# Single table rows fetched by SP: three whole pairs instead of two and a half, addressed by byte offsets

### What does this kernel compute?

```python
def forward(dense_x, sparse_idx, emb_tables, bot, top):       # idx (2048, 26, 4), tables (26, 12500, 64)
    x = dense_x
    for W, b in bot:                                           # 13 -> 512 -> 256 -> 64
        x = relu(x @ W.T + b)
    E = vmap(lambda tab, ix: tab[ix].sum(axis=1), in_axes=(0, 1), out_axes=1)(emb_tables, sparse_idx)
    Tcat = concatenate([x[:, None, :], E], axis=1)             # 27 vectors per sample
    Z = einsum('bim,bjm->bij', Tcat, Tcat)
    li, lj = tril_indices(27, k=-1)
    h = concatenate([x, Z[:, li, lj]], axis=1)                 # 64 + 351
    for i, (W, b) in enumerate(top):                           # 415 -> 512 -> 256 -> 1
        h = h @ W.T + b
        h = sigmoid(h) if i == len(top) - 1 else relu(h)
    return h
```

### What does the change do?

SP fetches all eight lookups of the third pair, GpSimd none of them. The tables are viewed as bytes, and the row number that SP loads into a register is now a byte offset in its table. VectorE makes the offsets from the row numbers with one left shift by 8, behind the work of the first span, and SP waits for it before its first row. The list of row numbers lies on two partitions of another part of its buffer.

```diff
-LAST_BY_SP = 4
...
-    by_both = fetches.index(ROWS_BY_SP[-1])
-    rows_by_sp = (len(ROWS_BY_SP) - 1) * rows_per_pair + LAST_BY_SP * lanes
+    rows_by_sp = len(ROWS_BY_SP) * rows_per_pair
...
     emb_rows = emb.rearrange("t r d -> (t r) d")
+    emb_bytes = emb.rearrange("t r d -> t (r d)").bitcast(U8)
...
-        row_list = corner[112:113, 0:rows_by_sp].bitcast(I32)
+        row_lists = corner[64:66, t1 + lanes:t1 + lanes + rows_by_sp // 2].bitcast(I32)
...
                     if n % ROWS_AT_ONCE == 0:
                         _, row_at[:] = nc.values_load_multi_w_load_instructions(
-                            row_list[:, n:n + ROWS_AT_ONCE],
-                            engines=[mybir.EngineType.SP], min_val=0, max_val=rows_per_table - 1,
+                            row_lists[n // (rows_by_sp // 2):n // (rows_by_sp // 2) + 1, n % (rows_by_sp // 2):n % (rows_by_sp // 2) + ROWS_AT_ONCE],
+                            engines=[mybir.EngineType.SP], min_val=0, max_val=(rows_per_table - 1) * 4 * dim,
...
-                    sp.dma_start(rows_in_place[lane:lane + 1, e % ROW_SLOTS, j // lookups, j % lookups, :],
-                                 emb[2 * k + j // lookups, bass.ds(row_at[n % ROWS_AT_ONCE], 1), :]
+                    sp.dma_start(rows_in_place[lane:lane + 1, e % ROW_SLOTS, j // lookups, j % lookups, :].bitcast(U8),
+                                 emb_bytes[2 * k + j // lookups:2 * k + j // lookups + 1, bass.ds(row_at[n % ROWS_AT_ONCE], 4 * dim)]
                                  ).then_inc(row_landed[e % ROW_SLOTS][j], 16)
...
-            sp.dma_start(row_list, row_idx).then_inc(row_idx_in, 16)
-            sp.wait_ge(row_idx_in, 16)
+            sp.dma_start(row_lists, row_idx).then_inc(row_idx_in, 16)
+            sp.wait_ge(offsets_made, 1)
             fetch_rows(0, rows_by_sp)
...
-                if m == by_both:
-                    pool.wait_ge(summed, fetches.index(ROWS_BY_SP[-1 - ROW_SLOTS]) + 1)
-                    for j in range(LAST_BY_SP, 2 * lookups):
-                        column = 2 * k * lookups + j
-                        pool.indirect_dma_start(
-                            out=rows_in_place[:, by_sp[m] % ROW_SLOTS, j // lookups, j % lookups, :], out_offset=None,
-                            in_=emb_rows, in_offset=bass.IndirectOffsetOnAxis(ap=row_ids[:, g, column:column + 1], axis=0),
-                        ).then_inc(gathered_beside, 16)
                 if m in by_sp:
                     continue
...
-                        by_queue = LAST_BY_SP if n == by_both else 2 * lookups
-                        for j in range(by_queue):
+                        for j in range(2 * lookups):
                             dve.wait_ge(row_landed[e % ROW_SLOTS][j], 16 * lanes * (e // ROW_SLOTS + 1))
-                        if n == by_both:
-                            dve.wait_ge(gathered_beside, 16 * (2 * lookups - LAST_BY_SP))
...
+            dve.wait_ge(row_idx_in, 16)
+            dve.tensor_scalar(row_lists, row_lists, (4 * dim).bit_length() - 1, None, ALU.logical_shift_left
+                              ).then_inc(offsets_made, 1)
             dve.memset(vec[:, :, second - 1], 0.0).then_inc(consts_set, 1)
             dve.memset(vec[:, :, columns:Q], 0.0).then_inc(consts_set, 1)
```

More of the change, by code:

```diff
@@ L9 @@
 I32 = mybir.dt.int32
+U8 = mybir.dt.uint8
 ALU = mybir.AluOpType
@@ L258, in dlrm_kernel @@
         row_idx_in = sem("row_idx_in")
-        gathered_beside = sem("gathered_beside")
+        offsets_made = sem("offsets_made")
         row_landed = [[sem(f"row_landed{n}_{j}") for j in range(2 * lookups)] for n in range(ROW_SLOTS)]
@@ L1159 @@
         "row_idx": np.stack([np.asarray(r_sparse_idx)[g * P:(g + 1) * P, 2 * k:2 * k + 2].transpose(1, 2, 0)
-                             for g, k in ROWS_BY_SP]).reshape(1, -1)[:, :-P * (8 - LAST_BY_SP)],
+                             for g, k in ROWS_BY_SP]).reshape(2, -1),
         "kept_idx": np.asarray(r_sparse_idx)[:, tables - MOST_KEPT:].transpose(0, 2, 1).reshape(-1, P, MOST_KEPT).transpose(1, 2, 0),
```

### What did one profiled run look like?

One profiled execution on the slowest core, in us unless ns is written; L12 is line 12 of the kernel. 1 busy time (PEld: TensorE's weight loads), 2 busy tenths in 40 slices (PEclk: granted clock), 3 DMA queues, 4 the chain that ended last, 5 costly groups with the idle time before them and its releaser, 6 DMA issues.

```text
span 1635.2 us, 45616 instructions
## 1 busy us (share of the span) xinstructions
PE 1432.6 (88%) x14956; PEld 1113.8 (68%) x14956; DVE 1234.3 (75%) x2320; ACT 1052.3 (64%) x2140; POOL 1218.4 (75%) x1293
## 2 busy tenths in 40 slices
PE   4888877999999898989999999999999999898747
PEld 1555555777777676777777877777787777676646
DVE  6899974888887778668778787887878786768433
ACT  4888863765674758566758566675757666758323
POOL 7777777777777777777777777777777777777773
PEclk9999987999999999999999999999999999999977
DMA  5977764444443424242444344344434344445110
GB/s 154 322 250 240 267 197 157 147 147 132 130 158 107 147 87 147 88 146 88 147 146 144 90 146 127 107 147 147 142 92 147 121 143 170 151 147 193 40 27 13
DMA packets 71813, 232.93 MB, mean 142 GB/s; under 512 B 30831, under 2 KB 41855, under 8 KB 62734
## 3 DMA queue, kind: packets, MB, share of 16 engines
q10 hardware_dynamic: 10390, 164.51, 26.6%
q0 software_dynamic: 41088, 42.16, 12.2%
q1 hardware_dynamic: 20102, 23.36, 4.7%
HBM read 201.02 MB, written 28.91 MB: 141 GB/s over the span
## 4 chain that ended last, share of the span: by engine, by line
PE 45%; POOL 15%; ACT 11%; issue 8%; DVE 5%; ACTq 0%; DMA 0%; DVEq 0%
PE kept_ps L884 24%; POOL fetched L438 15%; PE count_ps L866 8%; ACT counts L458 5%; ACT z L536 5%; PE work_ps L1044 4%; PE work_ps L953 3%; DVE counts L670 3%; PE work_ps L1052 2%; PE work_ps L1074 1%; PE work_ps L936 1%; DVE vec L731 1%; DVE sums L689 1%; PE work_ps L1064 1%; PE work_ps L973 1%
## 5 line engine op out<-in xcount | busy, mean ns | idle before, releaser
L438 POOL DMA_INDIRECT fetched<-in_emb,row_ids x1280 | 1213.2, 948 | 391.0 <-issue 388.5
L458 ACT ACTIVATE counts<-count_ps 128x784 bf16<-128x784 f32 (+1 forms) x720 | 623.7, 866 | 418.6 <-PE count_ps L866 404.3
L670 DVE CAST counts<-count_ps 128x784 bf16<-128x784 f32 (+1 forms) x720 | 661.9, 919 | 288.4 <-PE count_ps L866 253.7
L884 PE MATMUL kept_ps<-table,counts 128*128 128x192 bf16 x8820 | 868.6, 250 | 6.1 <-ACT kept_raw L506 5.9
L884 PEld LDWEIGHTS kept_ps<-table,counts 128*128 128x128 bf16 x8820 | 711.5, 99 | 131.5 <-issue 122.6
L866 PE MATMUL count_ps<-code_mask,lo_mask 32*128 32x392 bf16 x2880 | 257.7, 338 | 96.2 <-DVE counts L670 40.8
L662 DVE TENSOR_SCALAR code_mask<-ramp,kept_code 128x392 bf16<-128x392 f16 x720 | 246.6, 342 | 0.0
L866 PEld LDWEIGHTS count_ps<-code_mask,lo_mask 32*128 32x128 bf16 x2880 | 88.1, 91 | 226.6 <-issue 179.1
L536 ACT ACTIVATE z<-work_ps 32x56 f32<-32x56 f32 x896 | 230.8, 258 | 13.2
L689 DVE TENSOR_REDUCE sums<-fetched 128x128 f32<-128x512 f32 x160 | 163.9, 1032 | 38.8 <-DMA fetched<-in_emb,row_ids 38.7
L660 DVE TENSOR_SCALAR lo_mask<-ramp,kept_lo 128x128 bf16<-128x128 f16 x360 | 98.3, 273 | 0.0
(11 more groups left out here) (90 smaller groups left out, 679.4 us busy)
## 6 DMA issues: line engine op xcount, KB each, us to landing
table<-split_rows ACTq DMA_DIRECT2D x56, 2352.0 KB
rows_in_place<-in_emb SPq DMA_DIRECT2D x2560, 0.2 KB
split_rows<-table ACTq DMA_DIRECT2D x12, 2352.0 KB
fetched<-in_emb,row_ids POOLq DMA_INDIRECT x1280
vec<-in_kept_rows SPq DMA_DIRECT2D x56, 224.0 KB, 4.3
z<-in_kept_rows SPq DMA_DIRECT2D x28, 224.0 KB
tw0z_sb<-in_tw0z SPq DMA_DIRECT2D x1, 1792.0 KB
row_ids<-in_sparse_idx SPq DMA_DIRECT2D x1, 660.0 KB, 8.6
```

Of the source, the lines that this page charges most:

```text
L438: pool.indirect_dma_start(out=fetched[:, n % FETCH_RING, t, l, :], out_offset=None, in_=emb_rows, in_offset=bass.IndirectOffsetOnAxis(ap=r ...
L458: act.activation(counts_to(v, 0, act_banks(v)), counts_from(0, act_banks(v)), ACT.Copy).then_inc(low_copied, 1)
L670: dve.tensor_copy(counts_to(v, act_banks(v), 4), counts_from(act_banks(v), 4)).then_inc(high_copied, 1)
L884: last = pe.matmul(kept_out(at), counts[:, i % 2, c, :], table[:, k % 2, c, :], start=(at % 2 == 0 and h == 0 and c == 0), stop=(h == 1 an ...
```

### How fast was the old version?

| | |
|---|---|
| time, median of 3 runs | 1636.6 us (1635.04 to 1636.96) |
| profiled execution | 1636.96 us, span 1635.2 us |
| PE busy | 1432.6 us (88%) |
| DVE busy | 1234.3 us (75%) |
| POOL busy | 1218.4 us (75%) |
| ACT busy | 1052.3 us (64%) |
| GpSimd's gathers into the ring | 1280, 948 ns each |
| SP's single rows | 2560, 0.2 KB each |
| mean granted TensorE clock | 0.963 of full speed |

### What did the forecast say?

GpSimd's chain of gathers was taken to bound the end; four fewer at 1.25 us save 5.0 us from 1636.6, giving 1631.7 us if SP keeps up. Range 1628 to 1790 us.

### Did it help?

Slower: a run takes 8.9% more time than it did.

The changed kernel takes 1783.19 us (median of three runs, 1781.03 to 1783.55) against 1636.6 us: a ratio of 1.0895, with a 95% interval of 1.087 to 1.0919. It is 146.6 us slower.

What follows compares the result with a forecast made beforehand.

Steps and rivals of the forecast that it cites:

- the forecast's own limit: SP's single rows: to be in by 1585 us, 3072 rows from about 262 us may take 0.431 us each.
- that the register arithmetic falls away as an instruction: SP's work per row: its 46 ns and a share of idle time go, 0.08 to 0.09 us, leaving 0.42 to 0.43.
- the forecast's two multiplications: SP's register arithmetic for each row: two multiplications by constants, said to go with the change; no separate size given.
- What bounds the end: End of kernel: GpSimd's gathers, about 1.25 us each without a gap; four fewer win 5.0 us if SP keeps up.
- The start of SP: SP's first row: waits for the shift that VectorE does behind its last unit, so starts at about 262 us.
- A small slip in the sum: End of SP's rows: at 0.42 to 0.43 us a row, put near 1545 to 1580 us.
- The rival that came true: SP's rows: table-start addition stays, 0.48 to 0.49 us a row, kernel about 1780 to 1810 us; chance of slower 0.40.

### Why was the prediction wrong?

The main cause: SP must issue 3072 single rows before the finish can go on, one row took it 0.479 us, and so its last row left at 1736.4 us. VectorE waited 159.30 us for it, and the sum behind it, after which the finish runs, began at 1738.65 us against 1593.07 before: 145.6 of the 145.8 us by which the span grew. By the forecast's own limit the last row came 151 us after the 1585 us by which the pair was wanted; less the 5 us that four gathers fewer save on GpSimd, that is the measured 146.6 us within 0.3. Going back to 2560 rows, with byte offsets and shift kept, brought the time to 1636.98 us (ratio 1.0002 to the kernel before); keeping all 3072 rows and taking away the one register instruction ahead of each, with the table's start added by VectorE, brought it to 1631.43 us.

- **The step that failed: that the register arithmetic falls away as an instruction, with 0.08 to 0.09 us a row.** It was held for the likelier case. Only the scaling of the row number to bytes went, the forecast's two multiplications. An instruction stayed, an ALU_OP of 33 ns in place of the FUSED_REGOPS of 46 ns, and a row fell by 0.030 us, from 0.510 to 0.479. That it is the addition of the table's start is shown by the kernel in which VectorE adds it: there no ALU_OP is left. Scaling and addition had been one instruction, so dropping the scaling dropped no instruction. Where the instruction really went, a row took 0.410 us, 0.10 us under the 0.510 of row numbers, so the term itself was sized a little low and the error lay in the claim that it goes.
- **What bounds the end: right.** GpSimd's gathers, 1.25 us each, were said to set the end, and four fewer to be worth 5.0 us if SP keeps up. With VectorE adding the table's start, SP kept up, and the kernel took 1631.43 us against 1636.53 of the kernel before beside it: 5.1 us, where the forecast had 1631.7 us.
- **The start of SP: nearly right.** The wait for VectorE's shift was to put SP's start at about 262 us. Its first register load began at 262.0, its first row was issued at 264.3, and its trace shows a wait of 36.3 us for the shift. With the list loaded and shifted at the start of the kernel it took 1751.61 us in one run, so this was worth 31.6 us, no more.
- **The limit: borne out as far as it was tested.** A row was allowed 0.431 us at most. 0.410 us was fast enough, 0.479 us was not; no run lies nearer to it.
- **A small slip in the sum, without effect.** From 262 us, 3072 rows of 0.42 to 0.43 us end at 1552 to 1583 us, where the forecast has 1545 to 1580.
- **The rival that came true** had been named and priced: the addition stays, a row takes 0.48 to 0.49 us, SP ends at 1735 to 1770 us and the kernel takes 1780 to 1810. Measured were 0.479, 1736.4 and 1783.19 us, the fast end of it. It got a chance of 0.40 where it should have been the forecast. The trace before shows the number of instructions that SP runs for a row, but not the operations inside the fused one. The diff shows that the table is still chosen by a constant beside the register, so that constant was still to be added somewhere: the sign that was read too lightly.
- **The byte offsets alone helped.** With all three pairs by SP and row numbers instead, and no wait for a shift, the kernel took 1831.87 us in one run, 195.3 us more than the kernel before. The byte form was worth 48.7 us against that, in spite of its later start. What cost more was the move of 512 rows to an engine without time for them.

### What carries over to other kernels?

When work moves from an engine on the path to one that seems free, multiply the receiver's time for one item by all of its items and set the end against the moment the result is wanted: here about 0.43 us a row was the most allowed by the forecast's estimate, and 0.479 instead of 0.410 turned 5 us of gain into 147 us of loss. In a run of short instructions count the instructions that go, not the operations: one of 33 ns, taken out whole, gave 0.069 us a row, while the scaling taken out of a fused one gave 0.030. An address of which a constant part remained still cost an addition for each transfer here, so let whoever makes the offsets, VectorE with six instructions of 2.22 us together in the kernel that took 1631.43 us, put that part in too.

### What did the runs show of the hardware?

- A single-row DMA of 256 bytes held SP for 225 ns by row number and 225 to 228 ns by byte offset (medians); beside it MOVE took 29 ns, an ALU_OP 33 ns, the FUSED_REGOPS that makes the address from a row number 46 ns, and a load of 32 registers 2.1 to 2.2 us.
- The ALU_OP shown with 33 ns cost 0.069 us a row, about twice its duration: with it went some 41 ns of gaps between the instructions of a row (112 ns together with it, 71 without, on average between 300 and 1500 us).
- SP's pace was a little slower while the other engines worked: with row numbers 0.508 us a row beside them and 0.494 alone.
- In the 156 us in which TensorE was busy for only 4.07 us the granted clock was 0.52 on average, close to the lower of its two levels, 1.2 GHz. The finish behind it ran at 0.70 and took 42.4 us, as against 0.71 from 1594 us on and 42.1 us in the kernel before: the long wait added no more than 0.3 us to the finish.
